# A hybrid attention and expert kernel: first stage, output projection with feed-forward, and expert tiles restructured, and one key head's triangles inverted a stage earlier

### What does this kernel compute?

```python
x = x + attn_a(layernorm(x))       # 8 heads of 32; one QKV product, output projection with bias
x = x + ffn(layernorm(x))
x = x + attn_b(layernorm(x))       # 32 heads of 8, rotary, banded bias; output projection without bias
x = x + ffn(layernorm(x))
x = x + delta_net(layernorm(x))    # 16 key heads, 32 value heads, chunks of 64
x = x + experts(layernorm(x)); x = x + gated_scan(x); x = x + experts(layernorm(x))

def ffn(x):                        # hidden 1024; the Hadamard transform is applied to W2 instead
    return fwht(silu(x @ W1.T) * (x @ W3.T)) @ W2.T

def delta_net(x):                  # per chunk a unit lower triangle is inverted
    ...
    attn = -(k_beta @ k.T * decay_mask), strictly lower
    for i in range(1, 64): attn[i] += attn[i] @ attn
    attn = attn + eye(64)
    ...                            # then a recurrence over the 8 chunks of a sequence

def experts(x):                    # 8 experts, one of them for each token, and a shared one
    e, score = argmax(x @ router), sigmoid(max(x @ router))
    out = (silu(xs @ gate[e]) * (xs @ up[e])) @ down[e]       # xs = x * score
    return out + (silu(x @ shared_gate) * (x @ shared_up)) @ shared_down
```

### What was edited?

The constants, the Hadamard weights, the first layer norm and the Q, K and V products become one stage, with x loaded in four parts. The output projection, the layer norm and the feed-forward become one stage, with all feed-forward weights loaded at its start and the loop unrolled; the projection's bias is added on GpSimd. In the expert tiles TensorE turns the hidden rows of a tile before the gate and up products of the next one, and ScalarE's order follows. The first key head's blocks are inverted in the front stage, two VectorE steps a visit from visit 16 on, and the heads stage starts by loading them.

```diff
+def mix_and_feed(nc, name, X, XN, XT, w, gate_w, up_w, down_w, C, bias_row=None):
...
+            sp.dma_start(wp[:, :, :], tiles(w)).then_inc(ld, 16)
+            if bias_row is not None:
+                sp.dma_start(bp[:, :], bias_row.broadcast_to([P, DM])).then_inc(bl, 16)
+            for e in range(E):
+                for dst, src in ((wg, gate_w), (wu, up_w), (wd, down_w)):
+                    sp.dma_start(dst[:, e, :, :], tiles(src[e])).then_inc(wld[e], 16)
+
+        @blk.gpsimd
+        def _(pool):
+            if bias_row is not None:
+                pool.wait_ge(bl, 16)
+                for b in range(BATCH):
+                    x = X[:, TB * b:TB * b + TB, :]
+                    nc.gpsimd.tensor_tensor(x, x, bp[:, :].unsqueeze(1).broadcast_to([P, TB, DM]), ALU.add).then_inc(biased, 1)
+            N.roots(pool)
...
+            def project_out(u):
+                if u >= 2:
+                    pe.wait_ge(mixed, u - 1)
+                for i in range(2):
+                    t = 2 * u + i
+                    for k in range(KT):
+                        mm = nc.tensor.matmul(op[u % 2][:, i * DM:(i + 1) * DM], XT[:, k, t * P:(t + 1) * P], wp[:, k, :],
+                                              start=(k == 0), stop=(k == KT - 1))
+                mm.then_inc(made, 1)
...
+            pe.wait_ge(ld, 16)
+            for u in range(4):
+                project_out(u)
+            N.turn(pe, 0)
+            project_out(4)
+            project_out(5)
+            N.turn(pe, 1)
+            hidden(0)
+            project_out(6)
+            project_out(7)
+            N.turn(pe, 2)
+            hidden(1)
+            N.turn(pe, 3)
+            pe.wait_ge(N.copied, 2 * BATCH)
+            down(0)
+            for i in range(2, JOBS):
+                hidden(i)
+                down(i - 1)
+            down(JOBS - 1)
...
+            def mix(u):
+                if bias_row is not None:
+                    dve.wait_ge(biased, u // 2 + 1)
+                dve.wait_ge(made, u + 1)
+                x = X[:, 2 * u:2 * u + 2, :].rearrange("p t n -> p (t n)")
+                nc.vector.tensor_tensor(x, x, op[u % 2][:, :], ALU.add).then_inc(mixed, 1)
+
+            def norm(b):
+                mix(2 * b)
+                mix(2 * b + 1)
+                dve.wait_ge(mixed, 2 * b + 2)
+                N.statistics(dve, b)
+                N.scale(dve, b)
...
+            norm(0)
+            norm(1)
+            norm(2)
+            product(0)
+            norm(3)
+            product(1)
+            add(0)
+            for i in range(2, JOBS):
+                product(i)
+                add(i - 1)
+            add(JOBS - 1)
...
@@ -879,10 +878,11 @@
                 if q < SL:
                     chosen[q] = pe.value_load(EXP[0:1, q:q + 1], min_val=0, max_val=E - 1)
                     turn_rows(q)
+                if q >= 2:
+                    turn_hidden(q - 2)
                 if 1 <= q <= SL:
                     gate_up(q - 1, chosen[q - 1])
                 if q >= 2:
-                    turn_hidden(q - 2)
                     result(q - 2, chosen[q - 2])
             pe.wait_ge(hr, SL)
             pe.wait_ge(xtc, SL)
@@ -910,16 +910,17 @@
             for b in range(FIRST):
                 silu(b)
             for q in range(SL + 2):
+                if q >= 2:
+                    act.wait_ge(ht, q - 1)
+                    if q >= 4:
+                        act.wait_ge(yd, q - 3)
+                    nc.scalar.copy(HRT[q % 2][:, :, :], htp[q % 2][:, 0:F].rearrange("p (k n) -> p k n", k=KT)).then_inc(htc, 1)
                 if 1 <= q <= SL:
                     act.wait_ge(gu, q)
                     if q >= 3:
                         act.wait_ge(hr, q - 2)
                     nc.scalar.activation(SG[(q - 1) % 2][:, :], gup[(q - 1) % 2][:, 0:F], ACT.Silu).then_inc(sg, 1)
                 if q >= 2:
-                    act.wait_ge(ht, q - 1)
-                    if q >= 4:
-                        act.wait_ge(yd, q - 3)
-                    nc.scalar.copy(HRT[q % 2][:, :, :], htp[q % 2][:, 0:F].rearrange("p (k n) -> p k n", k=KT)).then_inc(htc, 1)
                     act.wait_ge(yd, q - 1)
                     if q >= 5:
                         act.wait_ge(yst[(q - 2) % 3], 16 * ((q - 2) // 3))
...
+def opening(nc, name, X, XN, XT, QKT, W, w2h, C, consts):
...
+        xp = [s.ps(f"xp{i}") for i in range(2)]
+        qb = [s.ps(f"qk_bank{i}") for i in range(3)]
+        vb = [s.ps(f"v_bank{i}") for i in range(2)]
+        hb = s.ps("had_bank")
+        N = Norm(nc, s, X, XN, XT, C, xp)
...
+            for b in range(BATCH):
+                sp.dma_start(X[:, b * TB:(b + 1) * TB, :], x[:, b * TB:(b + 1) * TB, :]).then_inc(xl[b], 16)
+                if b == 0:
+                    sp.dma_start(C.ident[:, :], consts["ident"]).then_inc(il, 16)
+                    sp.dma_start(wqk[:, :, :], tiles(W["a_qk"])).then_inc(wl, 16)
+                    sp.dma_start(bqk[:, :], W["a_qk_bias"]).then_inc(wl, 16)
+                    sp.dma_start(wv[:, :, :], tiles(W["a_v"])).then_inc(wl, 16)
+                    sp.dma_start(bv[:, :], W["a_v_bias"].broadcast_to([P, DM])).then_inc(wl, 16)
+            sp.dma_start(a[0][:, :, :], tiles(W["W2T"])).then_inc(hl, 16)
+            sp.dma_start(had[:, :], consts["hadamard"]).then_inc(hl, 16)
+            sp.dma_start(C.places[:, :], consts["places"]).then_inc(cl, 16)
+            sp.wait_ge(made, 1)
             rows = C.moe_xs.rearrange("(q p) d -> p q d", p=P)
             sp.dma_start(rows, C.zero[:, :].unsqueeze(1).broadcast_to([P, NT + 7, DM])).then_inc(C.zeroed, 16)
-            sp.wait_ge(ld, 48)
+            sp.wait_ge(hc, 4)
+            sp.dma_start(tiles(w2h), a[0][:, :, :]).then_inc(st, 16)
+            sp.wait_ge(cl, 16)
+            sp.wait_ge(st, 16)
...
+            pe.wait_ge(il, 16)
+            N.turn(pe, 0)
+            pe.wait_ge(wl, 64)
+            for b in range(BATCH):
+                pe.wait_ge(N.copied, 2 * (b + 1))
+                project_qk(b, 0)
+                project_qk(b, 1)
+                if b + 1 < BATCH:
+                    N.turn(pe, b + 1)
+                project_qk(b, 2)
+                project_qk(b, 3)
+                for t in range(TB * b, TB * b + TB):
+                    project_v(t)
+            pe.wait_ge(hl, 32)
+            pe.wait_ge(steps, 24)
+            for i in range(4):
+                if i >= 1:
+                    pe.wait_ge(hc, i)
+                nc.tensor.matmul(hb[:, :], had[:, :], a[1][:, 2 * i:2 * i + 2, :].rearrange("p a n -> p (a n)"),
+                                 start=True, stop=True).then_inc(hm, 1)
...
+            def values(b):
+                for t in range(TB * b, TB * b + TB):
+                    dve.wait_ge(vm, t + 1)
+                    nc.vector.tensor_tensor(XN[:, t, :], vb[t % 2][:, 0:DM], bv[:, :], ALU.add).then_inc(vc, 1)
+            for b in range(BATCH):
+                dve.wait_ge(xl[b], 16)
+                N.statistics(dve, b)
+                N.scale(dve, b)
+                if b == 0:
+                    dve.wait_ge(wl, 64)
+                if b >= 2:
+                    butterfly(b - 2)
+                if b >= 1:
+                    values(b - 1)
+            butterfly(2)
+            values(BATCH - 1)
             for i in range(4):
-                dve.wait_ge(made, i + 1)
-                nc.vector.tensor_copy(a[0][:, 2 * i:2 * i + 2, :], bank[i][:, :].rearrange("p (a n) -> p a n", a=2)
-                                      ).then_inc(copied, 1)
-
-        @blk.tensor
-        def _(pe):
-            pe.wait_ge(steps, 24)
-            for i in range(4):
-                nc.tensor.matmul(bank[i][:, :], h[:, :], a[1][:, 2 * i:2 * i + 2, :].rearrange("p a n -> p (a n)"),
-                                 start=True, stop=True).then_inc(made, 1)
+                dve.wait_ge(hm, i + 1)
+                nc.vector.tensor_copy(a[0][:, 2 * i:2 * i + 2, :], hb[:, :].rearrange("p (a n) -> p a n", a=2)).then_inc(hc, 1)
...
+def load_blocks_to_invert(sp, INV, l_d, g, sem):
+
+    for b in range(BATCH):
+        x = l_d[g * BATCH + b]
+        for h in range(GROUPS):
+            for k in range(2):
+                at = b * 32 + h * 16 + k * 8
+                src = bass.AP(x.tensor, x.offset + (h * CHUNK + k * HB) * SEQ + k * HB, [[CHUNK, NCH], [SEQ, HB], [1, HB]])
+                sp.dma_start(INV[at:at + NCH, :, :], src).then_inc(sem, 16)
+
+
+def invert_step(nc, INV, TMP, k):
+
+    m = k // 2 + 1
+    prod = TMP[:, 0:m * (HB - 1 - m)].rearrange("p (i k) -> p i k", i=m)
+    rest = INV[:, 0:m, m + 1:HB]
+    if k % 2 == 0:
+        return nc.vector.tensor_tensor(prod, INV[:, m:m + 1, m + 1:HB].broadcast_to([P, m, HB - 1 - m]),
+                                       INV[:, 0:m, m:m + 1].broadcast_to([P, m, HB - 1 - m]), ALU.mult)
+    return nc.vector.tensor_tensor(rest, rest, prod, ALU.add)
...
+                if i == 2 * BATCH:
```

(127 more changed lines are left out.)

192 lines of the change are left out of this document (79 added, 113 removed).

### What does the profiler show before the change?

How to read it: one execution, slowest core, us unless ns; L and a number is a source line. 1 busy time by engine, 2 the same in 40 slices (tenths; PEclk the granted TensorE clock), 3 DMA queues, 4 the chain that set the end, 5 groups by cost and what they waited for, 6 DMA issues and landing times. The chain is left out here.

```text
span 4660.2 us, 79489 instructions
## 1 busy us (share of the span) xinstructions
PE 4116.7 (88%) x27906; PEld 2752.5 (59%) x27906; DVE 2687.4 (58%) x7033; ACT 2263.5 (49%) x6179; POOL 650.4 (14%) x567
## 2 busy tenths in 40 slices
PE   5987988888888699968999999999999999978777
PEld 3555545555455466645667667666666666754444
DVE  3564357777733688865665665565666666432532
ACT  1551146666511466645565555655655656532121
POOL 0000010000000144431111111111111111111311
PEclk8788988898898799988999999999999999989879
DMA  2000000000000555553332332332322333222102
GB/s 71 1 1 24 22 30 2 2 2 2 4 21 8 167 204 206 208 171 70 85 81 72 85 84 70 85 79 68 83 75 74 76 84 79 63 67 69 34 28 80
DMA packets 402161, 318.91 MB, mean 68 GB/s; under 512 B 289201, under 2 KB 339057, under 8 KB 399729
## 3 DMA queue, kind: packets, MB, share of 16 engines
q1 hardware_dynamic: 398704, 305.53, 22.8%
q0 software_dynamic: 3072, 8.39, 0.6%
HBM read 195.94 MB, written 117.88 MB: 67 GB/s over the span
## 5 line engine op out<-in xcount | busy, mean ns | idle before, releaser
L2234 ACT ACTIVATE d_heads_VP<-d_heads_chain,d_GALL 128x128 f32<-128x128 f32 x512 | 187.5, 366 | 664.3 <-PE d_heads_chain L2136 662.7
L2380 DVE SCALAR_TENSOR_TENSOR d_heads_S<-d_heads_S,d_GALL,d_heads_chain 128x128 f32<-128x128 f32 x768 | 232.4, 344 | 436.6 <-PE d_heads_chain L2141 436.6
L599 ACT ACTIVATE b_heads_PR<-b_heads_sc,b_heads_NM 128x384 f32<-128x384 f32 (+3 forms) x512 | 272.5, 534 | 206.7 <-DVE b_heads_NM L667 206.7
L1844 DVE SCALAR_TENSOR_TENSOR d_front_CY<-d_front_proj,d_CW,d_front_CY 128x511 f32<-128x511 f32 (+2 forms) x384 | 274.1, 745 | 72.2 <-ACT d_front_CY L1762 67.7
L2050 PE MATMUL d_heads_value<-all_XT,d_heads_WVZ 128*128 128x512 f32 x512 | 272.7, 616 | 29.8 <-DMA d_heads_WVZ<-w_d_qkvz 29.8
L2313 POOL TENSOR_TENSOR d_heads_RM<-d_heads_MS,d_heads_mhalf 128x4 f32<-128x4 f32 x128 | 130.3, 1018 | 1202.4 <-DVE d_heads_MS L2393 1202.4
L2358 DVE SCALAR_TENSOR_TENSOR d_heads_CY<-d_heads_value,d_CW,d_heads_CY 128x511 f32<-128x511 f32 (+2 forms) x384 | 284.9, 742 | 1.8
L2071 PE MATMUL d_heads_value<-d_heads_WVZ,all_XT 128*128 128x256 f32 x1024 | 273.8, 391 | 11.0 <-DVE d_heads_CY L2358 11.0
L2168 PE MATMUL d_heads_projected<-d_heads_WO,d_heads_OT 128*128 128x256 f32 x1024 | 275.5, 393 | 0.7 <-ACT d_heads_OT L2253 0.7
L2141 PE MATMUL d_heads_chain<-d_heads_VP,d_heads_KD 64*128 64x128 f32 x1792 | 220.8, 323 | 54.1 <-ACT d_heads_VP L2234 54.1
L2372 DVE SCALAR_TENSOR_TENSOR d_heads_UU<-d_heads_chain,d_GALL,d_heads_VB 128x128 f32<-128x128 f32 x448 | 156.6, 350 | 193.3 <-PE d_heads_chain L2123 193.3
(11 more groups left out here) (330 smaller groups left out, 8946.1 us busy)
## 6 DMA issues: line engine op xcount, KB each, us to landing
d_kq<-d_front_KQ SPq DMA_DIRECT2D x64, 768.0 KB, 4.4
d_heads_KQ<-d_kq SPq DMA_DIRECT2D x64, 768.0 KB, 4.9
d_heads_GE<-d_gerows SPq DMA_DIRECT2D x128, 256.0 KB, 5.3
d_front_GR<-d_grows SPq DMA_DIRECT2D x32, 512.0 KB, 6.5
d_it<-d_front_LI SPq DMA_DIRECT2D x64, 256.0 KB, 2.1
d_l<-d_front_LI SPq DMA_DIRECT2D x64, 256.0 KB, 4.0
d_heads_ITB<-d_it SPq DMA_DIRECT2D x128, 128.0 KB, 2.7
d_heads_INV<-d_l SPq DMA_DIRECT2D x256, 32.0 KB
```

What stands on the lines that cost most here:

```text
L599: nc.scalar.activation(PR[p % 3][j][:, 0:width(p)], SC[p % 2][j][:, 0:width(p)], ACT.Exp, bias=NM[:, u % 2, t, slot:slot + 1], scale=-1.0 ...
L1844: stt(y, FB[2 * (i % 2) + c][:, 0:SEQ - j], CW[:, n, 3 - j:4 - j], y, ALU.mult, ALU.add).then_inc(convstep if j < 3 else convs, 1)
L2380: stt(S[:, h, :], S[:, h, :], gate(i, GEL0 + h, c), R[h][:, HD:2 * HD], ALU.mult, ALU.add).then_inc(su, 1)
```

### How fast was the old version?

| | |
|---|---|
| Measured time, median of 3 | 4650.03 us (4638.96 to 4663.01) |
| The profiled execution: time, span | 4662.02 us, 4660.2 us |
| Busy share: TensorE, VectorE, ScalarE, GpSimd | 88%, 58%, 49%, 14% |
| Mean granted clock of TensorE | 0.921 of full speed |
| First attention's output projection and norm; the feed-forward's first product | from 363 us; at 404.83 us |
| Front stage of the delta net; its heads stage | 1554 to 2063 us; from 2065.5 us |
| Heads stage: first inversion step, last one, first product of the recurrence | 2080.51, 2107.43, 2125.81 us |
| One inversion step's product, mean of 480 | 435 ns |

### What did the forecast say?

The prediction took TensorE to bound the kernel, with the change acting where it stands idle between stages. Its terms, 35 + 22 + 25 + 30 - 8 = 104 us, gave 4546 us, in a range of 4515 to 4582.

### What happened to the run time?

The kernel now needs 2.9% less time.

The changed kernel takes 4515.24 us (median; 4512.70 to 4524.12). Its ratio to the kernel before is 0.9712, with a 95% interval of 0.9676 to 0.9748: 134.8 us less than 4650.03 us (117 to 151 us by the interval). A fourth execution of the kernel before took 5277.81 us, 13% above the others, and is left out as a slow one. The forecast was 4546 us in a range of 4515 to 4582, from a gain of 104 us.

A forecast was written before the change was run, and what follows sets the result against it.

The forecast's parts named there:

- charged 8 us for the 60 inversion steps: Front stage: added VectorE work and slower steps beside GpSimd use up half of the slack, costing 8 us.
- 27 had been forecast: Front stage: VectorE, busy for 382 of 458 us, gets about 27 us more within 30 visits.
- The slower end that was named: Front stage: VectorE sets the pace, 30 visits stretch by 3 us each (90 us), other gains 75 us, giving 4665 us.
- The collisions with GpSimd that were feared: Front stage: inversion steps that meet GpSimd take longer; one took 1.32 us.
- The merged stages were put at 22 us: Two projections with norm: loads, barriers and most of the norm hide behind products, saving 10 and 12 us.
- The start of the heads stage was put at 30 us: Heads stage start: without block loads ahead of value weights and the inversion's chain, the first visit starts some 30 us earlier.
- The opening was put at 35 us: Opening as one stage: about 13, 54 and 15 us, so attention starts near 82 instead of 117 us, 35 us earlier.
- In the expert tiles 25 us were forecast: Expert tiles: nearly all of TensorE's 27.9 us wait for ScalarE's copy of the turned hidden rows goes, 25 us.
- GpSimd's bias additions do hold up the first root: First merged projection and norm: GpSimd's four bias additions stand before the first root; gain taken as 10 us, the other's 12.
- two causes: Heads stage start: 16 block loads ahead of the value weights, and the inversion's chain from 2080.5 to 2107.4 us; together some 30 us.

### Why was the prediction right, and what its sum left out?

The kernel became 135 us faster (ratio 0.9712, 0.9676 to 0.9748), at 4515.24 us; 4546 us had been forecast, from a gain of 104 us, and that the range from 4515 us holds the result, by 0.24 us, is luck. The main cause is idle time of TensorE that is gone from five places. In the stretches that the change touches, the profiles show 133 us less: 40 in the opening, 29 in the two places where projection, norm and feed-forward were merged, 36 at the start of the heads stage and 28 in the two expert stages. 104 of these 133 us are idle time of TensorE, and 29 us are a shorter busy time for the same products. With one part alone the kernel took 31, 29, 32 and 28 us less (the opening, the merged stages, the moved inversion, the order of the expert tiles), each known to about 8 us, 120 us together.

The mechanism was right at every place; each stretch gave more than its term, and one charge was for nothing. The 29 us that the stretches gave beyond the sum are 8 of that charge, 7 in the merged stages, 6 at the start of the heads stage, 5 in the opening and 3 in the expert stages:

- **The front stage was charged 8 us for the 60 inversion steps, and pays nothing.** With the first key head's inversion moved alone, VectorE is busy for 22 us more there (27 had been forecast), and the stage takes 503.3 us against 503.1 us before. In the five kernels that were profiled without the steps it takes 496.9 to 510.0 us, in the three with them 499.7 to 503.3. TensorE's idle time in it is 27.0 to 28.5 us without the steps and 28.4 to 28.6 us with them, so in idle time they cost 1.6 us at most. The forecast set VectorE's added work against its free time as if the stage's length hung on that. It is TensorE that sets it: the stage's length goes with TensorE's busy time, 469.0 us in the shortest and 481.7 us in the longest, and the steps filled time in which VectorE waited for ScalarE. The slower end that was named, with VectorE as the stage's pace and 90 us more, did not come. The costliest group of VectorE in the front stage, from the page of the kernel before (busy us, mean ns, idle before, releaser):

```profile
L1844 DVE SCALAR_TENSOR_TENSOR d_front_CY<-d_front_proj,d_CW,d_front_CY 128x511 f32<-128x511 f32 (+2 forms) x384 | 274.1, 745 | 72.2 <-ACT d_front_CY L1762 67.7
```

and from the page of the kernel after:

```profile
L1956 DVE SCALAR_TENSOR_TENSOR d_front_CY<-d_front_proj,d_CW,d_front_CY 128x511 f32<-128x511 f32 (+2 forms) x384 | 271.9, 745 | 46.3 <-ACT d_front_CY L1867 41.7
```

  Its wait ahead of the convolution's taps fell from 72.2 to 46.3 us, 26 us that took the steps in; with the inversion moved alone it was 51.0 us, and 67.6 to 79.0 us in the kernels without the steps. The collisions with GpSimd that were feared are there, a step beside a GpSimd operation takes up to 1.14 us in place of 0.4 or less, but they fall into the same free time.
- **TensorE's own work was taken at its old durations, so that the sum held little but idle time.** The merged stages were put at 22 us and gave 29: their idle time fell by 10.7 and 11.4 us, as forecast, and their busy time by 2.6 and 4.7 us besides, at a granted clock of 0.96 and 0.97 where it had been 0.94. The start of the heads stage was put at 30 us, which is what its idle time fell by (29.6); the busy time fell by 6.5 us more, at a clock of 0.69 where it had been 0.53. The opening was put at 35 us and gave 39.7, with 6.7 us of it in the busy time. It had been forecast to take 13 us to the first projections, 54 us of products and 15 us behind them; it took 12.0, 49.4 and 13.0. The old opening had been read as 117 us long, where the profile has 114.1, which took back 3 us of that. The new one's granted clock is given as 0.98 where the old opening's was 0.87; the 0.98 is doubtful, since the rows say 1.00 from the first product on, though the first eight products of Q and K took 5.89 us and the next eight 3.60.

  What the lower clock costs is seen in the kernel before at the opening's value products. TensorE stood for 5.2 us ahead of them. Its granted clock was then 0.51 (the lower of its two levels, 1.2 of 2.4 GHz) from 98 to 101 us, and 1.00 from 104 to 107 us, and 3 us held 8 of the same products first and 16 later:

```profile
98.00:101.00 3.00, 3.00 (x8) 2.37 (x8) 0.85 (x2) 0.00 (x0) 0.00 (x0) 0.51 0.00 0
104.00:107.00 3.00, 3.00 (x16) 2.65 (x15) 1.41 (x4) 0.00 (x0) 0.00 (x0) 1.00 0.00 0
```

  In the kernel after, TensorE does not stand idle ahead of them. They, and the turning of the normalized rows, are the same instructions before and after, with the means below. The lower busy time comes with the change and not by chance: the opening is busy for 53.0 to 53.5 us in the three kernels that have the new one and for 58.2 to 59.9 in the five that don't, a merged stage for 186.5 to 188.8 against 191.2 to 192.7, the start of the heads stage for 18.4 to 19.6 against 23.1 to 25.1. The groups of instructions in the kernel before (busy us, mean ns, idle before):

```profile
L121 PE MATMUL ln_xp<-all_ident,all_XN 128*128 128x128 f32 x32 | 7.6, 427 | 13.3 <-DVE all_XN L103 13.3
L340 PE MATMUL a_v_bank<-a_v_w,all_XT 128*128 128x256 f32 x64 | 16.2, 420 | 5.2 <-DMA a_v_bias<-w_a_v_bias 5.2
```

and in the kernel after:

```profile
L177 PE MATMUL open_xp<-all_ident,all_XN 128*128 128x128 f32 x32 | 5.2, 314 | 12.0 <-DVE all_XN L160 12.0
L1336 PE MATMUL open_v_bank<-open_w_v,all_XT 128*128 128x256 f32 x64 | 14.5, 379 | 0.0
```

- **In the expert tiles 25 us were forecast and 28 measured, and that these are close is luck.** The 25 us were idle time. The wait for ScalarE's copy did go from 27.9 to 1.1 us, but about 5 us came back as a longer wait for the rows of a tile (11.4 to 16.1 us), and the idle time of the two stages fell by 19.4 us only. The other 8.6 us are busy time, which was not in the forecast. The granted clock did not rise here (0.84 and 0.86 before, 0.82 and 0.85 after). 4.4 us of the 8.6 are in the products that used to stand behind the wait, recorded at 380 in place of 404 ns each; the rest was not taken apart. With the order of the tiles alone the wait for the rows was 12.6 us and the two stages were 32 us shorter, so the longer wait does not come with the order; why it differs stays open.
- **GpSimd's bias additions do hold up the first root**, as forecast: in the first merged stage they take 9.27 us, and VectorE waits 3.46 us for the root, where it waits 1.19 us in the other stage, which has no bias. That stage gave 13 us and the other 16, but most of this difference is busy time: the idle time fell by 10.7 and 11.4 us.

```profile
320.72 9.27 POOL L221 TENSOR_TENSOR all_X<-all_X,mix_bias 128x1024 f32<-128x1024 f32 x4 [278.95 <-DMA mix_bias<-w_a_proj_bias]
...
331.18 1.38 DVE L160 TENSOR_SCALAR all_XN<-all_X,mix_ln_meanvar,mix_ln_rstd 128x256 f32<-128x256 f32 x4 [3.46 <-POOL mix_ln_rstd L169]
```

At the start of the heads stage the forecast named two causes, the 16 block loads ahead of the value weights and the inversion's chain. The profiles put them in order, one of each kernel, by the time from the stage's first instruction to the first state increment: 62.6 us before; 64.0 us with the value weights first and the chain kept; 39.3 us with the chain moved and the loads still first; 26.5 us with both. The chain, with the storing and loading of what it made, is worth 23 us by itself, the order nothing by itself, and 13 us more once the chain is gone.

The 149.6 us between the two profiled executions are not all the change's. The first attention, the same instructions in all kernels, took 244.6 us in the profile of the kernel before, 241.4 with the inversion moved alone, and 237.4 to 238.0 in the six other kernels, among them three with the old opening ahead of it. Its 7 us are therefore no effect of the change. The stretches behind the 133 us don't hang on that one execution: each of them lies within 3 us of the same old stage in every other kernel that keeps it. What stays open is how the untouched stages come to differ from kernel to kernel, by 7 us in the first attention and 13 us in the front stage; this is also why the four parts timed alone can't be held against 133 us more closely than some 15 us.

### What carries over to other kernels?

A term of a forecast that removes idle time of TensorE between stages is worth the idle time and, besides, a part of the busy time of what follows: read the granted clock of that stretch, and where waits hold it well below 1, as in the opening and at the start of the heads stage here, expect the products themselves to shorten. Work that is added to an engine which waits in a stage bound by another can go into its waits, as the 60 steps did: set it against the rows of idle time before its instructions, not against its busy share. And before a difference between two profiles is put down to a change, look at the stages that are the same code: here they moved by up to 13 us.

### What did the runs show of the hardware?

The length of an untouched stage depends on the kernel around it: the front stage without the steps took 503.1, 510.0, 505.3, 503.8 and 496.9 us in five kernels, and its granted clock was 0.97, 0.96, 0.96, 0.97 and 0.98 in that order; where the clock was lower TensorE was busy for longer (481.7 us in the slowest, 469.0 in the fastest). The Trainium skill says on the page "TensorE: Matmul & The Clock Gate", in Part 1, "What's actually happening", that the number of matmuls at the lower level varies from run to run with the phase at the kernel's start. The spread here, of 13 us and with the clock, would fit that, but it is a spread between kernels; whether one kernel's stages spread as far from one execution to the next was not seen, since each has one profile.

Of the 60 inversion steps in the front stage with the inversion moved alone, 12 took 0.66 to 1.16 us, in groups of one or two for each key head, and the others at most 0.6. All 12 ran beside GpSimd's operations on 128x512 elements, which take about 1 us each. The Trainium skill, on the page "SBUF — State Buffer", section "SBUF: two separate sides", says that VectorE, in an operation with two inputs in SBUF, and GpSimd, in one that reads SBUF, share a pair of ports as an exclusive lock for the whole instruction, so that the one that comes second is blocked and does not merely get a smaller share. That agrees with these 12, which were held for part of such an operation and then ran at their own pace. It does not agree with 14 other steps, which lie inside a GpSimd power of 128x32 elements: the power takes 5.43 us and reads SBUF too, and the steps took 0.24 to 0.41 us, their usual time. This goes by the profile's spans, which are rough for GpSimd.
